# Closing rows 2, 3, 4 and 14: first chunk rounded and split instead of multiplied as float32

## The diff under test

Four of the ten native chunks, (2,0), (3,0), (4,0) and (14,0), lose the flag. They take a place in the ring, ScalarE rounds them, VectorE subtracts, and TensorE does six rounded products in place of two float32 ones. The lists of the engines are otherwise in the same order.

```diff
+ALL_SPLIT = (2, 3, 4, 14)
+
...
             self.at[r, i] = len(self.chunks)
             self.chunks.append(Chunk(CLOSE, r, blocks - GROUP + i // CHUNKS, i % CHUNKS, [("close", r)], home,
-                                     i == 0 and home is None))
+                                     i == 0 and home is None and r not in ALL_SPLIT))
```

## What the kernel has to compute

```
h   = relu(A @ (x @ W1) + b1)
h   = relu(A @ (h @ W2) + b2)
out = layernorm(x + h)          # over the 128 features, eps = 1e-5
```

## Baseline

| | |
|---|---|
| median of 3 runs | 1443.26 us (1443.23 to 1443.48) |
| profiled execution | 1443.24 us, span 1441.3 us |
| PE busy | 1431.5 us, 99% |
| DVE busy | 1078.6 us, 75% |
| ACT busy | 904.9 us, 63% |
| granted TensorE clock | 0.999 |
| DMA queue q1 | 442.42 MB, 87.9% of 16 engines' span |

### Its profile

How to read it: one execution, slowest core, us unless ns; L and a number is a source line. 1 busy time by engine, 2 the same in 40 slices (tenths; PEclk the granted TensorE clock), 3 DMA queues, 4 the chain that set the end, 5 groups by cost and what they waited for, 6 DMA issues and landing times.

```text
span 1441.3 us, 16793 instructions
## 1 busy us (share of the span) xinstructions
PE 1431.5 (99%) x6388; PEld 1179.8 (82%) x6388; DVE 1078.6 (75%) x1045; ACT 904.9 (63%) x945; POOL 0.2 (0%) x4
## 2 busy tenths in 40 slices
PE   8999999999999999999999999999999999999998
PEld 6888888888888888888888888888888888888776
DVE  6999999977777766767667667667667567677887
ACT  6888878766666655656556555556545455555676
POOL 0000000000000000000000000000000000000000
PEclk9999999999999999999999999999999999999999
DMA  9999999999999988888888888888888788989894
GB/s 383 408 409 401 407 401 399 328 331 327 320 332 325 323 274 287 295 283 288 266 280 278 278 265 279 268 262 280 265 262 266 251 256 296 324 298 328 294 325 175
DMA packets 125792, 443.89 MB, mean 308 GB/s; under 512 B 13968, under 2 KB 14736, under 8 KB 125712
## 3 DMA queue, kind: packets, MB, share of 16 engines
q1 hardware_dynamic: 125424, 442.42, 87.9%
q10 hardware_dynamic: 288, 0.39, 0.1%
HBM read 438.57 MB, written 4.19 MB: 307 GB/s over the span
## 4 chain that ended last, share of the span: by engine, by line
PE 98%; DMA 1%; DVE 0%; ACT 0%; SPq 0%; issue 0%
PE one L635 14%; PE one L637 14%; PE one L636 14%; PE again L637 11%; PE again L635 11%; PE again L636 11%; PE two L637 6%; PE two L635 6%; PE two L636 6%; PE again L632 1%; PE small L645 1%; PE one L660 1%; DMA a_raw<-a_t 1%; DVE side L515 0%; DVE stats L525 0%; DVE a_lo L468 0%
## 5 line engine op out<-in xcount | busy, mean ns | idle before, releaser
L468 DVE TENSOR_TENSOR a_lo<-a_raw,a_hi 128x1024 fp32r<-128x1024 f32 x798 | 971.0, 1224 | 339.5 <-ACT a_hi L370 295.4
L370 ACT CAST a_hi<-a_raw 128x1024 fp32r<-128x1024 f32 x798 | 838.4, 1051 | 519.3 <-PE two L637 332.3
L635 PE MATMUL one<-a_hi,x_lo 128*128 128x512 f32 x882 | 344.6, 391 | 2.1 <-DVE a_lo L468 2.0
L636 PE MATMUL one<-a_hi,x_hi 128*128 128x512 f32 x882 | 343.2, 389 | 0.0
L637 PE MATMUL one<-a_lo,x_hi 128*128 128x512 f32 x882 | 343.2, 389 | 0.0
L635 PE MATMUL again<-a_hi,h_lo 128*128 128x512 f32 x586 | 233.5, 399 | 0.0
L637 PE MATMUL again<-a_lo,h_hi 128*128 128x512 f32 x586 | 228.2, 389 | 0.0
L636 PE MATMUL again<-a_hi,h_hi 128*128 128x512 f32 x586 | 228.1, 389 | 0.0
L635 PEld LDWEIGHTS one<-a_hi,x_lo 128*128 128x128 f32 x882 | 165.6, 188 | 37.4 <-issue 2.8
L637 PEld LDWEIGHTS one<-a_lo,x_hi 128*128 128x128 f32 x882 | 165.5, 188 | 34.4
L636 PEld LDWEIGHTS one<-a_hi,x_hi 128*128 128x128 f32 x882 | 165.6, 188 | 34.0
(11 more groups left out here) (72 smaller groups left out, 481.1 us busy)
## 6 DMA issues: line engine op xcount, KB each, us to landing
a_raw<-a_t SPq DMA_DIRECT2D x811, 512.0 KB, 5.2
x_again<-x_n SPq DMA_DIRECT2D x16, 256.0 KB, 4.7
side<-x_n SPq DMA_DIRECT2D x15, 256.0 KB, 6.6
out<-x_again SPq DMA_DIRECT2D x15, 256.0 KB, 5.2
h_lo_place<-a_t SPq DMA_DIRECT2D x6, 512.0 KB, 7.0
x_hi_place<-a_t SPq DMA_DIRECT2D x3, 512.0 KB, 6.2
side<-x_n ACTq DMA_DIRECT2D x1, 256.0 KB, 4.2
w_sb<-w SPq DMA_DIRECT2D x2, 64.0 KB, 5.2
```

The source lines that it names most:

```text
L370: nc.scalar.copy(hi(n), raw(n)).then_inc(a_hi_made, 1)
L468: nc.vector.tensor_tensor(lo(n), raw(n), hi(n), ALU.subtract).then_inc(a_lo_made, 1)
L635: nc.tensor.matmul(total(s), lo_of[:, c.kb, k], hi(n)[:, t, :], start=begins, stop=False)
L636: nc.tensor.matmul(total(s), hi_of[:, c.kb, k], hi(n)[:, t, :], start=False, stop=False)
```

## Forecast, written ahead of the run

The prediction took TensorE to bound the closing stage: stalls of 2 x 2.0 + 4 x 0.65 = 6.6 us, less 1.4 us saved, make 5.2 us more. It forecast 1448.5 us, range 1446.0 to 1450.8.

## Timing with the edit

About level: a run takes 0.45% more time than it did.

The changed kernel takes 1449.74 us (median of 6 executions, 1448.76 to 1450.77), the kernel before 1443.24 us beside it (6 executions, 1443.04 to 1443.48): 6.5 us more, a ratio of 1.0045 (95% interval 1.0034 to 1.0055). The profiled execution took 1450.52 us with a span of 1448.7 us, 7.4 us above the span of before.

A forecast was written before the change was run, and what follows sets the result against it.

The forecast's parts named there:

- TensorE bounds the stage and gains 0.35 us a chunk: Closing stage: six rounded products take 1.37 us against 1.72 us for a native chunk, saving TensorE 1.4 us in all.
- a long chain (buffer freed, cast, subtraction, `complete`): Ahead of sum_out: added rounding and subtraction precede something TensorE waits for, about 3.4 us from freeing to the matmul.
- Two long stalls of 2.0 us: Before sum_out(w-1), w = 2 and 3: only one chunk, 1.37 us, after the buffer is freed; TensorE stalls some 2.0 us each.
- four short ones of 0.65 us: For w = 1, 4, 13 and 14: two chunks (2.75 us) lie between, leaving about 0.65 us of stall each.
- The sum, 5.2 us more: Whole kernel: 6.6 us of stalls less TensorE's saving of 1.4 us, so 5.2 us more.
- The way to the other side: Closing stage: complete runs early enough or engines make up the delay, leaving only TensorE's saving: 1441.9 us, not slower.

## Review

### Why the prediction was right, and what it left out

The main cause: TensorE waits for `complete` ahead of six `sum_out`s, since VectorE issues `complete(w-1)` (the addition that readies row w-1 for `sum_out`, the product with W2) behind a subtraction that now has to wait for a buffer of the ring which TensorE frees only one or two chunks before it needs `complete`. It is mainly the order, not the amount of work: with all the added casts and subtractions kept and only `complete` moved ahead in VectorE's list, the kernel took 1442.87 us for 1449.74 us, against 1443.36 us of the kernel before. Moving `complete` is worth 6.9 us, the clock's dip included, and with it the change is 0.5 us faster than before by the medians, which the interval of the ratio (0.9987 to 1.0005) doesn't separate from none.

Point by point:

- **TensorE bounds the stage and gains 0.35 us a chunk.** Right, and slightly too small. With `complete` moved ahead, the distance from sum_out(0) to sum_out(1) was 4.99 us for 5.38 us before, and the next two were 6.35 and 6.34 us for 6.75 us: 0.39 to 0.41 us a chunk. The bound doesn't hold to the very end: in the changed kernel the chain that ended last leaves TensorE at 1426.35 us and runs over ScalarE and VectorE to the last `complete`. The native chunk took 1.72 us, so 0.86 us for each of its two float32 products, and three rounded products take 0.68 us, 0.228 us each. The Trainium skill ("FP8 and Floating Point Precision", section "TensorE Precision Notes") says that a true float32 product takes four passes through the array; the trace comes near it: 0.86 us is 3.8 times the 0.228 us of a rounded product.
- **The added subtraction lies ahead of `complete`, and a long chain (buffer freed, cast, subtraction, `complete`) ends at `sum_out`.** Right. It was said to be 3.4 us from the freed buffer to `sum_out`'s matmul. In the changed kernel TensorE was done with (3,0) and began the chunk behind it at 1351.24 us, and sum_out(2) began at 1354.74 us: 3.5 us.
- **Two long stalls of 2.0 us, four short ones of 0.65 us (and perhaps 0.3 more in row 14).** Right in places and nearly in size. With 0.35 us added back where a chunk was changed, they cost 0.45 us (sum_out(0)), 1.96 (1), 2.20 (2), 0.87 (3, without the clock), 0.51 (12) and 0.88 (13): 6.9 us for the 6.6 us that went into the forecast's sum. With the 0.39 to 0.41 us a chunk measured above it would be 7.1 us. That the long stalls need two changed rows in succession is borne out by the kernel with row 3 native again: no wait of TensorE was over 0.64 us, and it took 1445.87 us, 3.9 us less for one chunk of four.
- **The sum, 5.2 us more.** It was 6.5 us in the medians and 7.4 us in the profiled span. What was missing is mainly TensorE's clock; stalls larger by 0.3 us and another 0.3 us in small pieces behind them make up the rest of the profiled span's difference. After the wait of 1.98 us ahead of sum_out(2) the clock stood at 1.2 GHz in the profiled execution until about 1358.5 us, its products took 0.43 us instead of 0.23 us, and the way to sum_out(3) took 8.87 us, against 7.28 us in a kernel with the same wait and no dip: 1.6 us. The prediction treated a stall as lost time only and named no price for what follows it; the width of its range, up to 1450.8 us, covered this. The executions of the changed kernel lie in two groups 1.5 us apart, so the median may carry half of this; that was not shown execution by execution.
- **The way to the other side, 1441.9 us if the other engines make up the delay.** Even with all stalls of the order gone, 1442.87 us was reached. The missing 1 us shows in two places: VectorE, with no idle time in rows 2 to 4, lets TensorE wait 0.5 us ahead of sum_out(4), and from sum_out(14) to (15), where ScalarE comes to the last norms later, it takes 0.75 us more; with (14,0) native again and `complete` of rows 12 and 13 in its old places it took 4.31 us as before. That the added work does this is likely but not shown apart from the order. Four subtractions that wait for no buffer, added ahead of `complete` in the kernel before, cost 1.3 us (1444.64 us): VectorE's work has a price at that place in its list even without the wait for the ring.

### What to carry to other kernels

Ask of each work item added to an in-order list what stands behind it, and where the item's buffer is freed; the chain from that release to the next consumer on the bounding engine, less what that engine has to do meanwhile, is the stall (3.4 us less 1.37 us or 2.75 us here). Such a cost is not the same for every item: an item in the ring takes a place that its neighbours relied on. Here giving up the middle one of three changed rows in succession took back 3.9 us of the 6.5 us, and the three chunks that stayed changed cost 2.5 us together. If a short step feeds the bounding engine, put it ahead of long work in its list, and take the price of a stall on TensorE as open upwards, since the clock may fall behind it.

### What the runs showed that was not expected

- The clock fell to 1.2 GHz after two waits of 1.70 and 1.98 us with 6.6 us of work between them, in a stage where TensorE's waits before them had been 0.35 us at most. The Trainium skill ("TensorE: Matmul & The Clock Gate", section "What's actually happening") names two states of the clock gate, 1.2 and 2.4 GHz, and none between them; the trace agrees: 0.50 in the slices from 1356 to 1358, and values between only in slices in which it changed. In the execution with one wait of 1.98 us behind one of 0.34 us the granted clock stayed at 1.00. What decides between the two was not found.
- The changed kernel's times spread over 2.0 us (1448.76 to 1450.77), the kernel's before over 0.4 us (1443.04 to 1443.48).
- Moving `complete` by one more subtraction, where it had already been moved ahead of one, was worth another 1.1 us (1443.96 to 1442.87 us): a wait of 0.34 us in the timeline stood for 0.5 us of TensorE's pace, and one of 0.45 us for 0.7 us.
